# Recommendation-model tower: the last two transposed groups of each unit placed between gram steps, and the first unit's weight pieces and float conversions reordered

### Which function is being tuned?

```python
combined = jnp.concatenate([dense_output[:, None, :], embeddings], axis=1)
interactions = jnp.einsum('bfd,bgd->bfg', combined, combined)
iu, ju = jnp.triu_indices(27, k=1)
z = jnp.concatenate([dense_output, interactions[:, iu, ju]], axis=1)
h = jnp.concatenate([z, r_dense_output], axis=1)
h = jnp.maximum(h @ W_top1 + b_top1, 0.0)
h = jnp.maximum(h @ W_top2 + b_top2, 0.0)
y = h @ W_top3
```

### Which lines change?

Transposed groups (1,2) and (1,3) (tile, group) of every unit move out of the look-up loop: one goes behind the first gram step of tile 0, the other behind the second. The other six spread over the ten look-ups as they did in unit 0 already. In unit 0 the late pair is split in the same way. ScalarE makes the float chunks 1, 2 and 3 of unit 1 earlier (chunk 1 behind the first late transposed group, chunk 2 between gram steps, chunk 3 behind look-up 2); the weight pieces are cut in the order 0, 2, 1, 3, 4, 5 at other places; the add of the last piece is split off its cut; and SyncE issues the loads of pieces 3 to 5 ahead of the write of the grams.

```diff
--- before.py
+++ after.py
@@ -195,11 +195,10 @@
 
             return flat(gram[:, :, :])[:, t * F * Q:(t + 1) * F * Q].rearrange("p (f q) -> p f q", q=Q)
 
-        T_AFTER = {0: (0, 0), 1: (0, 1), 2: (0, 2), 3: (0, 3), 4: (1, 0), 5: (1, 1), 6: (1, 2), 7: (1, 3)}
-        T_FIRST = {1: (0, 0), 2: (0, 1), 4: (0, 2), 5: (0, 3), 7: (1, 0), 9: (1, 1)}
-        T_LATE = [(1, 2), (1, 3)]
+        T_AFTER = {1: (0, 0), 2: (0, 1), 4: (0, 2), 5: (0, 3), 7: (1, 0), 9: (1, 1)}
         FLOAT_AFTER = {1: 2, 3: 3, 5: 4}
-        PIECE_AFTER = {0: 2, 1: 3, 2: 4, 3: 5}
+        FLOAT_OF_1 = {2: 3, 5: 4}
+        PIECE_ORDER = [0, 2, 1, 3, 4, 5]
         PAIRS_AFTER = 7
         WARM = 54
         assert NC == 5
@@ -226,7 +225,7 @@
             def load_piece(i):
                 to = piece[PIECE_AT[i]]
                 if i >= 3:
-                    sp.wait_ge(w_lo_done, [0, 0, 0, 1, 3, 5][i])
+                    sp.wait_ge(w_lo_done, [0, 0, 0, 1, 2, 5][i])
                 if i < ZC:
                     sp.dma_start(to[0:ZP, :], w_top1[D + i * ZP:D + (i + 1) * ZP, :]).then_inc(s_piece[i], 16)
                     if i == ZC - 1:
@@ -305,15 +304,14 @@
                     last_unit()
                     break
                 load_dense(u + 1)
+                if u == 0:
+                    for i in range(ZC, PIECES):
+                        load_piece(i)
                 write_gram(u)
                 if u == 0:
-                    load_piece(3)
-                    load_piece(4)
-                    sp.wait_ge(w_lo_done, 2)
+                    sp.wait_ge(w_lo_done, PIECE_ORDER.index(1) + 1)
                     sp.wait_ge(s_ones, 1)
                 read_pairs(u)
-                if u == 0:
-                    load_piece(5)
                 for c in range(1, NC):
                     load_chunk(u + 2, c)
 
@@ -387,11 +385,14 @@
 
             def cut_piece(i):
                 src, hi, lo = piece_of(i)
-                if i == PIECES - 1:
-                    dve.wait_ge(s_piece[i], PIECE_COMES[i])
-                    nc.vector.tensor_tensor(src, src, piece[TAIL_AT], ALU.add).then_inc(s_sum, 1)
-                dve.wait_ge(w_hi_done, i + 1)
+                dve.wait_ge(w_hi_done, PIECE_ORDER.index(i) + 1)
                 nc.vector.tensor_tensor(lo, src, hi.bitcast(fp32), ALU.subtract).then_inc(w_lo_done, 1)
+
+            def add_tail():
+                i = PIECES - 1
+                src, _, _ = piece_of(i)
+                dve.wait_ge(s_piece[i], PIECE_COMES[i])
+                nc.vector.tensor_tensor(src, src, piece[TAIL_AT], ALU.add).then_inc(s_sum, 1)
 
             def cut_h(u, a):
                 dve.wait_ge(h_hi_done, 2 * u + a + 1)
@@ -442,13 +443,14 @@
             make_hot(1, 1)
             dve.wait_ge(tab_lo_done, NX)
             nc.vector.memset(pairs[96:P, ZC - 1, :], 1.0).then_inc(s_ones, 1)
-            for i in range(2):
-                cut_piece(i)
             for u in range(U):
                 if u:
                     cut_h(u - 1, 0)
                     cut_h(u - 1, 1)
                 cut_dense(u)
+                if u == 0:
+                    cut_piece(0)
+                    cut_piece(2)
                 if u + 1 == U:
                     cut_tile_0()
                     for c in range(ZC):
@@ -461,8 +463,14 @@
                         make_hot(u + 1, k + 2)
                     else:
                         make_hot(u + 2, k + 2 - NX)
-                    if u == 0 and k in PIECE_AFTER:
-                        cut_piece(PIECE_AFTER[k])
+                    if u == 0 and k == 0:
+                        cut_piece(1)
+                    if u == 0 and k == 1:
+                        cut_piece(3)
+                        cut_piece(4)
+                        add_tail()
+                    if u == 0 and k == 2:
+                        cut_piece(5)
                     if k == PAIRS_AFTER:
                         cut_pairs(u)
 
@@ -578,15 +586,17 @@
                     to_float(0, k // 2 + 1)
                 if k >= 2:
                     looked_up(0, k - 2)
-                    if k - 2 in T_FIRST:
-                        turned(0, *T_FIRST[k - 2])
+                    if k - 2 in T_AFTER:
+                        turned(0, *T_AFTER[k - 2])
             to_float(1, 0)
             act.wait_ge(s_small, 32)
             for u in range(U):
                 if u + 1 == U:
                     gram_out(u, 0, 0)
+                    turned(u, 1, 2)
                     hidden_1(u - 1, 0)
                     gram_out(u, 0, 1)
+                    turned(u, 1, 3)
                     hidden_1(u - 1, 1)
                     gram_out(u, 1, 0)
                     hidden_2(u - 1)
@@ -600,32 +610,41 @@
                         cut_tile_1(c)
                     break
                 gram_out(u, 0, 0)
+                if u == 0:
+                    cut_piece(0)
+                    cut_piece(2)
+                turned(u, 1, 2)
                 if u:
                     hidden_1(u - 1, 0)
+                else:
+                    to_float(1, 1)
                 gram_out(u, 0, 1)
+                turned(u, 1, 3)
                 if u:
                     hidden_1(u - 1, 1)
                 else:
-                    for t, g in T_LATE:
-                        turned(0, t, g)
-                    cut_piece(0)
+                    cut_piece(1)
+                    to_float(1, 2)
                 gram_out(u, 1, 0)
                 if u:
                     hidden_2(u - 1)
                 else:
-                    cut_piece(1)
+                    cut_piece(3)
+                    cut_piece(4)
                 gram_out(u, 1, 1)
-                to_float(u + 1, 1)
+                if u:
+                    to_float(u + 1, 1)
+                floats = FLOAT_AFTER if u else FLOAT_OF_1
                 for k in range(NX):
                     looked_up(u + 1, k)
                     if k in T_AFTER:
                         turned(u + 1, *T_AFTER[k])
-                    if k in FLOAT_AFTER:
-                        to_float(u + 1, FLOAT_AFTER[k])
+                    if k in floats:
+                        to_float(u + 1, floats[k])
                     elif k == NX - 3:
                         to_float(u + 2, 0)
-                    if u == 0 and k in PIECE_AFTER:
-                        cut_piece(PIECE_AFTER[k])
+                    if u == 0 and k == 1:
+                        cut_piece(5)
                     if k == PAIRS_AFTER:
                         cut_pairs(u)
                 if u:
@@ -772,13 +791,15 @@
                 spread_ids(c)
             for k in range(NX):
                 look_up(0, k)
-                if k in T_FIRST:
-                    turn(0, *T_FIRST[k])
+                if k in T_AFTER:
+                    turn(0, *T_AFTER[k])
             for u in range(U):
                 if u + 1 == U:
                     grams(u, 0, 0)
+                    turn(u, 1, 2)
                     layer_1(u - 1, 0)
                     grams(u, 0, 1)
+                    turn(u, 1, 3)
                     layer_1(u - 1, 1)
                     grams(u, 1, 0)
                     layer_2(u - 1)
@@ -789,15 +810,15 @@
                     break
                 grams(u, 0, 0)
                 if u:
+                    turn(u, 1, 2)
                     layer_1(u - 1, 0)
                 else:
                     look_up(1, 0)
+                    turn(0, 1, 2)
                 grams(u, 0, 1)
+                turn(u, 1, 3)
                 if u:
                     layer_1(u - 1, 1)
-                else:
-                    for t, g in T_LATE:
-                        turn(0, t, g)
                 grams(u, 1, 0)
                 if u:
                     layer_2(u - 1)
```

### What did one profiled run look like?

One profiled execution on the slowest core, in us unless ns is written; L12 is line 12 of the kernel. 1 busy time (PEld: TensorE's weight loads), 2 busy tenths in 40 slices (PEclk: granted clock), 3 DMA queues, 4 the chain that ended last, 5 costly groups with the idle time before them and its releaser, 6 DMA issues.

```text
span 378.7 us, 14538 instructions
## 1 busy us (share of the span) xinstructions
PE 338.0 (89%) x6331; PEld 322.1 (85%) x6331; DVE 191.0 (50%) x710; ACT 214.1 (57%) x304; POOL 255.7 (68%) x264
## 2 busy tenths in 40 slices
PE   3878677759899998999899999999999899998897
PEld 1878566759789998999789998999899888998897
DVE  5968521756516862377217751577238631771111
ACT  4747532857338853587238843785368724884222
POOL 6778777777777777777777777777777777730000
PEclk9969986698999999999999999999999999999999
DMA  7965632863425633546326642553355422610330
GB/s 210 254 155 166 208 92 72 260 180 88 105 73 197 165 87 86 174 113 162 85 68 210 158 107 67 198 152 100 81 198 127 132 59 67 213 50 4 92 92 1
DMA packets 34240, 48.36 MB, mean 128 GB/s; under 512 B 19770, under 2 KB 21690, under 8 KB 34177
## 3 DMA queue, kind: packets, MB, share of 16 engines
q1 hardware_dynamic: 25084, 30.53, 27.0%
q0 software_dynamic: 8192, 16.79, 16.9%
q10 hardware_dynamic: 901, 0.11, 0.2%
HBM read 36.91 MB, written 10.49 MB: 125 GB/s over the span
## 4 chain that ended last, share of the span: by engine, by line
POOL 59%; PE 20%; issue 19%; DMA 2%; ACT 0%
POOL emb L339 59%; PE op L648 6%; PE wp L657 5%; PE gp L677 3%; PE gp L705 2%; PE tp L666 1%; DMA emb<-in_tbl,idx 1%; PE wp L759 1%; DMA idx<-in_ids 1%; PE op L690 0%; PE wp L729 0%; PE gp L690 0%; PE op L691 0%; PE op L692 0%; PE tp L692 0%
## 5 line engine op out<-in xcount | busy, mean ns | idle before, releaser
L339 POOL DMA_INDIRECT emb<-in_tbl,idx x256 | 254.8, 995 | 79.5 <-issue 77.7
L380 DVE TENSOR_SCALAR hot<-idx_hot 125x256 fp32r<-125x256 f32 x640 | 148.7, 303 | 74.8 <-PE op L648 64.5
L648 PE MATMUL op<-hot,tab_hi 125*128 125x256 f32 x640 | 171.9, 304 | 14.3 <-DVE hot L380 14.3
L648 PE MATMUL op<-hot,tab_lo 125*128 125x256 f32 x640 | 165.1, 294 | 0.0
L648 PEld LDWEIGHTS op<-hot,tab_hi 125*128 125x128 f32 x640 | 129.0, 202 | 16.3 <-DVE hot L380 16.0
L648 PEld LDWEIGHTS op<-hot,tab_lo 125*128 125x128 f32 x640 | 129.3, 202 | 0.0
L472 ACT ACTIVATE embT<-tp 128x512 f32<-128x512 f32 x64 | 83.4, 1306 | 5.1 <-PE tp L666 5.1
L472 ACT ACTIVATE embT<-op 128x256 f32<-128x256 f32 x80 | 55.9, 698 | 31.1 <-PE op L648 28.5
L677 PE MATMUL gp<-embT 128*32 128x27 f32 x4096 | 54.7, 196 | 11.5 <-issue 5.4
L677 PEld LDWEIGHTS gp<-embT 128*32 128x32 f32 x4096 | 45.8, 110 | 21.6 <-issue 17.4
L472 ACT ACTIVATE gram<-gp 128x432 f32<-128x432 f32 x32 | 30.3, 945 | 59.6 <-PE gp L677 59.6
(11 more groups left out here) (103 smaller groups left out, 267.3 us busy)
## 6 DMA issues: line engine op xcount, KB each, us to landing
idx_hot<-in_ids_hot SPq DMA_DIRECT2D x35, 256.0 KB
scratch<-gram SPq DMA_DIRECT2D x7, 864.0 KB, 3.7
emb<-in_tbl,idx POOLq DMA_INDIRECT x256
scratch<-gram SPq DMA_DIRECT2D x7, 416.0 KB, 5.0
spare<-scratch SPq DMA_DIRECT2D x77, 27.0 KB
emb<-in_tbl SPq DMA_DIRECT2D x4, 448.0 KB
gram<-in_tbl SPq DMA_DIRECT2D x3, 448.0 KB
spare<-in_tbl SPq DMA_DIRECT2D x3, 448.0 KB
```

Of the source, the lines that this page charges most:

```text
L339: nc.gpsimd.indirect_dma_start(emb[t][:, f, :], None, tables[f], bass.IndirectOffsetOnAxis(ap=idx[:, u * TILES + t, f:f + 1], axis=0),).th ...
L380: last = nc.vector.tensor_scalar(hot[n % 2][:, c, :], ids_of, float(c), None, ALU.is_equal)
L648: last = nc.tensor.matmul(op[n % 2][:, 0:N], part_of[:, k, c, :], hot[n % 2][:, c, :], start=(c == 0 and part_of is tab_hi), stop=(c == VC ...
```

### How long did it take before?

| | |
|---|---|
| median of 3 runs | 384.92 us (380.36 to 386.63) |
| the profiled execution: its own time | 380.56 us |
| its span | 378.7 us |
| TensorE matmul busy | 338.0 us (89%) |
| TensorE weight load busy | 322.1 us (85%) |
| GpSimd busy | 255.7 us (68%) |
| ScalarE busy | 214.1 us (57%) |
| VectorE busy | 191.0 us (50%) |
| mean granted clock of TensorE | 0.964 of full speed |

### Faster or slower?

The kernel now needs 3.3% less time.

| | before | after |
|---|---|---|
| median | 383.64 us (4 runs, 380.36 to 386.63) | 371.39 us (4 runs, 368.4 to 375.45) |
| ratio to before, 95% interval | | 0.967 (0.961 to 0.972) |
| profiled execution: its time, its span | 380.56, 378.7 us | 369.34, 367.5 us |
| mean granted clock of TensorE | 0.964 | 0.981 |

What follows compares the result with a forecast made beforehand. It took TensorE to bound the kernel from unit 1 on; 7.0 (one-hot waits) + 1 (clock) + 2.0 (gathered rows) = 10.0 us, less about 1 us of new waits, gave 9 us: 376.0 us, between 370 and 383.

Steps and rivals of the forecast that it cites:

- The waits of the first unit: Unit 0, 45 to 100 us: of TensorE's 8.4 us of waits for one-hots about 7.0 us go, 1.4 us stay.
- about 1 us of new waits: Unit 0, between the gram steps: new waits on late copies take back about 1 us.
- the strongest way to end slower: Unit 0: last piece's add, ahead of look-up 4's one-hots, waits for its load; about 389 us; chance of slower 0.06.
- The later places of the transposes: Last transposes about 10 us later: GpSimd no longer catches up; a lead up to about 10 us lasts to the end.
- Lifting the clock: Unit 0, 60 to 80 us, granted clock 0.72: fewer pauses may lift it, taken as 1 us.
- the two terms together: Unit 0: 7.0 us of waits less about 1 us of new waits, plus 1 us for the clock.
- TensorE bounds this kernel from unit 1 on: From unit 1: TensorE busy nearly without a break, waiting only 2.0 us for gathered rows between 100 and 300 us.
- The 2.0 us of waits for gathered rows: TensorE, 100 to 300 us: these waits go, as the later transposes keep GpSimd from catching up; 2.0 us.

### Why the prediction came out as it did

The main cause of the measured 12.3 us: two limits lay one behind the other, and the change moved both. In the first unit TensorE waited 8.4 us for one-hot matrices, because ScalarE made their float ids behind the gram copies and behind a weight piece. Later the gathers held it: GpSimd issued one every 1.30 us and was done at 335.8 us before and 335.3 us after, and the last transposes started at 338.2 and 339.4 us. What the new places of the transposes changed is the work left behind them, 28.1 us of the span instead of 40.5. With the first unit's order changed alone the kernel took 384.8 us, no gain, and waited 14.2 us for gathered rows. With the transposes' places changed alone it took 377.9 us. Both together gave 371.4.

- **The waits of the first unit were said to shrink by 7.0 us, with about 1 us of new waits: right in kind, somewhat high.** The idle time of TensorE between the first unit's first gram step and the second's fell from 13.4 to 8.7 us, by 4.7 instead of 6. For one-hots it waited 3.5 instead of 8.4 us: the 2.79 us wait went, the 4.16 us wait left 1.50 us, since VectorE still stands 3.95 us for the last weight piece ahead of those one-hots, and the first rose from 1.46 to 2.00 us. That stand for the last piece is what was named as the strongest way to end slower; it came, and cost 1.5 us. With the float conversions put back to their old places the one-hot waits were 9.0 us again, and the stretch took 50.9 instead of 43.5 us. The order of the weight pieces, which I had given part of the credit, moved it by at most about 1 us.
- **The later places of the transposes were said to be slack that keeps the lead: right, and the heart of the change.** Without them the lead of the first unit was gone by the first gram step of unit 1 (96.52 us against 96.56 before).
- **Lifting the clock was said to be worth 1 us: too little.** The stretch shrank by 9.1 us, 0.9 of it two transposed groups that only moved elsewhere. Less idle time is 4.7 us, and 3.5 are left for the same matmuls at a higher granted clock, 0.88 of full speed instead of 0.81. This split holds for the one execution of before that was traced. In two other traces with the old order of the first unit, one with the later transposes alone and one with fewer gathers alone, the clock of the stretch was 0.84 and 0.87, and the same reckoning gives 5.4 and 2.9 us, and 7.6 and 1.3 us. So the clock was worth 1.3 to 3.5 us, and the two terms together 8.2 to 8.9 us where 7.0 were forecast. I had priced the clock low, though a look-up of 16 matmuls took 3.4 us at 1.2 GHz and 1.9 us at 2.4 GHz in the trace of before.
- **"TensorE bounds this kernel from unit 1 on": wrong.** I took the short waits for gathered rows, 2.0 us, as the grip of the gathers. The chain of waits went through GpSimd for 59% of the span, to 293 us, and with the transposes' places changed alone the share fell to 2% and the time to 377.9 us. An engine that trails another closely waits little for it and can still be held by it: grams of units 1, 2, 3 and 4 started 41.6, 41.6 and 41.8 us apart before, which is the pace of 32 gathers (41.6 us), and 40.8, 40.7 and 41.2 after. It was not held all the way: the next three units of before took 40.2, 41.2 and 40.7 us. With a quarter of the gathers of units 1 to 7 left out, the kernel before took 377.8 us, but its gram steps were also 3.2 us shorter in all, so that run does not price the gathers' grip by itself.
- **The 2.0 us of waits for gathered rows were said to go, with the lead kept whole to the end: wrong.** They rose to 6.0 us behind 100 us, since TensorE was now far enough ahead to meet the gathers at the new places. In the last unit 2.9 us of a lead of 14.1 were given back, with a wait of 1.68 us and the 24 matmuls behind it at 4.37 instead of 2.84 us. With fewer gathers the changed kernel took 366.5 us.

The forecast of 376.0 us lay 8.9 us below the 384.9 us then known; the kernel came out 13.5 us below that, and 12.3 below the median with a fourth run, 383.6 us. That the forecast came as near as it did is partly luck, since too much for the waits and too little for the clock cancel in part, and 2.0 us were counted for waits that in fact rose. Of the 11.2 us between the two profiled executions 3.65 us lie ahead of all reordered work: the first gram step starts anywhere between 40.3 and 43.9 us in executions whose code up to there is alike. How much of this head start reached the end is not shown; the changed kernel met the gathers again at 333 us, and they do not start earlier for it.

The Trainium skill, in "Perfetto Trace Analysis", section "Optimization Strategies", advises to work on the engines that block the critical path when the matmul engine sits idle. The runs here agree if the path is read from the chain, where GpSimd had 59%, and not from the largest waits: taking away the largest, 8.4 us for one-hots, gained nothing by itself.

### What carries over to other kernels?

Two engines of nearly the same pace hide each other: the waits between them are short, and the one that holds the other is seen in the chain of waits, not in the sum of waits. The chain names the engine and not the price: here the share of GpSimd fell from 59 to 2% with the later places alone, and the time by 1.1%. Before a wait is removed, work out how far ahead the freed engine may run until it meets the next supplier, and move what it would stand for (here transposes of late rows) behind work that is ready. When a stretch runs at half clock, price all its matmuls at both speeds; here the clock was worth 1.3 to 3.5 us, where 1 us had been put down. A run that takes work away to test a limit can speed up more than the limit; compare the parts that should not change.

### What did the hardware show that I had not expected?

Gram steps run slower while gathers are issued. In the kernel before a step of 128 matmuls took mostly 1.5 to 2.0 us in units 1 to 6, and 1.29 us in the last unit, behind the last gather, with the full clock granted in both. With fewer gathers, steps of 1.29 us also stand in the middle of the kernel, where GpSimd issues nothing: at 187.83 us with GpSimd idle from 187 to 194 us. Why it is so was not tested.

A short wait can cost about twice its length. In the last unit TensorE stood 1.68 us for gathered rows; its granted clock was 0.78 from 332 to 336 us and 0.79 from 336 to 340, and 24 matmuls took 4.37 us instead of 2.84, so 3.2 us in all. It does not always follow, and the length of the pause alone does not decide it: in the kernel before, a pause of 1.37 us at 350.83 us was followed by matmuls at full speed. So was one of 1.96 us at 212.4 us in the kernel with the first unit's order changed alone and fewer gathers, while one of 1.43 us at 209.8 us in the changed kernel with fewer gathers was followed by 3.4 us at half clock.

The way of a gathered group is long beside its issue, and not constant. In the changed kernel TensorE stood six times for gathered rows from 50 us on; the transposes started 1.7 to 3.8 us after the issue of the group's last gather, of 0.94 to 1.03 us, had ended, 2.8 us in the wait at 333 us. The Trainium skill, in "DMA: Bandwidth & Descriptors", section "Anatomy of one DMA — SWDGE (gpsimd) path", gives a fixed cost of about 2.0 us plus the bytes at 436 GB/s, most of it the receipt of the write; for 64 KB that is an estimate of 2.15 us, which lies inside the measured range. It is the pace that set the time here, though, not this way: one gather every 1.30 us on average, mostly 0.94 to 1.03 us of issue and 0.3 us between.
